# Attention with latent keys and values: where the four value products of a step stand in TensorE's order

## The chip, the cores and the metric

The kernel runs on one core of one Trainium2 chip. The metric is device time in microseconds (us) of one execution of the program; less is better. Engines are named as in the profile: TensorE is PE (PEld its weight loads), VectorE is DVE, ScalarE is ACT, GpSimd is POOL, SyncE is SP (SPq where it issues DMAs).

## The reference

x is (8, 512, 256), float32. One layer of attention with a latent for the queries and one for keys and values, then a mixture of experts; each is followed by a residual and a layer norm. Cut to what matters:

```python
q = (x @ wq_a_w + wq_a_b) @ wq_b_w + wq_b_b            # 16 heads, 128 + 64 (rope)
ckv = x @ wkv_a_w + wkv_a_b                            # 64 latent + 64 (rope)
kv = compressed_kv @ wkv_b_w + wkv_b_b                 # k_nope, v per head
scores = einsum('bqhd,bkhd->bhqk', qf, kf) / sqrt(128)
probs = softmax(scores)
out = einsum('bhqk,bkhd->bqhd', probs, v) @ wo_w + wo_b
x = layernorm(x + out)
x = layernorm(x + routed_and_shared_experts(x))        # top 6 of 8 gates, 6 experts, 2 shared units
```

## The kernel before

**Folding.** The key matrix is multiplied into the query weights and the value matrix into the output weights ahead of time, so that per head a query row of 128 (64 latent, 64 rope) meets one key array of 128 that all heads share, and probabilities meet the 64 latent values (`v_lat`). Scores, query projection and output projection work on pairs of high and low parts in the format fp32r (`q_hi`, `q_lo`, `k_hi`, `k_lo`, `g_hi`, `g_lo`); the value products work in float32.

**Steps.** The attention is walked in steps, one for each pair of heads: 8 batches of 8 pairs, 64 steps. "Step p" below is the step in which the scores of pair p (0 to 7) of its batch are made. It is a software pipeline written out by hand: in the step of pair S the other arguments of `step` are pairs before or after it, Q the next one (its query is projected), R the one before (its last turn and its inverse sums), T two before (value products), U three before (scaling), O four before (output projection), N five before (normalising, if O's batch is through). `walk` calls `step` on every engine in the same order; a loop over the batches has seven turns, the eighth batch stands behind it. Step 6 also makes the latents of the next batch (`latent`), step 7 turns its values (`values_turned`), steps 3 and 4 carry the residual, the statistics and the normalising of the batch before.

**A step on TensorE** (L486 to L557) has four blocks of scores, s0 to s3 (two query tiles of 128 by 512 keys each, six matmuls; a block is half a head). Between them stand project(O), query(Q, 2) behind s0; query(Q, 0) and values_of(T, 0) behind s1; query(Q, 1) and values_of(T, 1) behind s2; values_of(T, 2) and values_of(T, 3) behind s3. In the text q2, q0, q1 are the queries with c = 2, 0, 1 (two matmuls each, all into the one bank `q_bank`), and v0 to v3 the value products of key tiles 0 to 3 (L468: two products, one per head, of 512 columns, which show as four matmul records). Blocks k and k + 2 share a bank of scores, so s2 waits for the exponentials of block 0, and so on. q1 waits until VectorE has read q0's result (L436, `q_evac[0]`, released by L927); q0 waits for L921. v0 waits for the probabilities' regrouping and for the bank of the values to be read:

```python
if kt == 0:
    pe.wait_ge(pt_set[T.buf], T.moved)
    ...
    pe.wait_ge(u_raw_set, T.after(3))
```

**VectorE** (L976 to L1017) takes the row maximum of each block (L981). Behind block 0 it scales the values of U (L950), reads q2 (L921), turns block 3 of R in 32 by 32 squares (L936), inverts R's sums (L940) and turns those (L944, which waits for the stores of the inverse sums of the pair before to have landed); behind block 1 it reads q0 (L927) and turns block 0 of S; behind blocks 2 and 3 it turns blocks 1 and 2. The latents are read by L892 and L899 behind the turns of step 6; L909 and L915 make keys and values of the next batch in step 7.

**ScalarE** makes the exponentials (L764), reads q1 (L724) and casts the query (L728). **GpSimd** adds the rotated part (L1207, L1213), makes the low part of each half of the query (`q_lo`, L1202; s0 waits for half 0, s2 for half 1), the low part of the scaled values (L1197), and in step 4's tail normalises the rows (L1183 to L1186).

**SyncE** issues all DMAs from one queue, in order. For each pair `regroup` waits for the last turn of the pair, issues 16 DMAs that bring the turned probabilities to the partitions that the value products want (L325), then four stores of the inverse sums (L332), waits for those to land and issues two loads that spread them (L337). Once in a turn of the loop, behind the regroup of pair 3 and ahead of that of pair 4, it loads x (L357), waits for GpSimd's normalising and stores x1 (L345), and loads the next x (L351).

Of the kernel before, what the change touches and what calls it, by code (L numbers as in the profile page):

```python
# [47 lines left out]
def program(nc, t, out):  # L48
    ctx = ExitStack()
    with ctx:  # L50
# [351 lines left out]
        def _(pe):  # L402
# [12 lines left out]
            def latent(c, dst, L):  # L415

                if c == 0:
                    pe.wait_ge(xt_loaded, pe.snap(16 * L.b + 16))
                for d in range(DC):
                    mm = pe.matmul(dst[:], w_a[:, d, c], x_t[:, d], start=(d == 0), stop=(d == DC - 1))  # L420
                mm.then_inc(proj[c], 1)

            def values_turned(dst, V):

                for k in range(TT):
                    mm = pe.transpose(dst[:, k * P:(k + 1) * P], k_rope[:, k * P:(k + 1) * P], ident[:])
                mm.then_inc(v_turned, 1)

            def query(Q, c):
                if c == 2:  # L430

                    pe.wait_ge(q_evac[1], Q.n1)
                elif c == 0:
                    pe.wait_ge(rot_set, Q.n1)
                else:
                    pe.wait_ge(q_evac[0], Q.n1)  # L436
                for s in range(2):
                    mm = pe.matmul(q_bank[:], wq_split[:, Q.pair, s, c * P:(c + 1) * P], cq[:],  # L438
                                   start=(s == 0), stop=(s == 1))
                mm.then_inc(qproj[c], 1)  # L440

            def g_half(r):

                for h in range(8 * r, 8 * r + 8):
                    a = (h // 2) % 4
                    half = 64 * (h % 2)
                    mm = pe.matmul(z_bank[half:half + 64, a // 2, (a % 2) * DIM:(a % 2) * DIM + DIM], wv[:, h], wo[:, h],
                                   start=True, stop=True)
                mm.then_inc(g_made, 1)

            def bias_half(r):

                for h in range(8 * r, 8 * r + 8):
                    mm = pe.matmul(u_bank[:, 0:DIM], b_v[:, h:h + 1].to_broadcast([P, P]), wo[:, h], start=(h == 0), stop=(h == HEADS - 1))
                if r == 1:
                    mm.then_inc(g_made, 1)

            def values_of(T, kt):
                if kt == 0:

                    pe.wait_ge(pt_set[T.buf], T.moved)
                    if T.pair == 0:
                        pe.wait_ge(v_set, T.b1)

                    pe.wait_ge(u_raw_set, T.after(3))
                for h in range(2):
                    rhs = probs_t[:, T.buf].rearrange("p (i h t k c) -> p h k t i c", i=4, h=2, t=TT, k=TT)[:, h, kt]
                    mm = pe.matmul(u_bank[64 * h:64 * h + 64, :], v_lat[:, kt], rhs, start=(kt == 0), stop=(kt == TT - 1))  # L468
                if kt == TT - 1:
                    mm.then_inc(pv, 1)  # L470

            def project(O):
                pe.wait_ge(u_lo_set, O.n2)
                if O.pair == 0:

                    pe.wait_ge(z_set, O.b1)
                for q in range(TT):
                    cols = slice(q * P, (q + 1) * P)
                    dst = z_bank[:, q // 2, (q % 2) * DIM:(q % 2) * DIM + DIM]
                    end = O.pair == PAIRS - 1 and q % 2 == 1  # L480
                    pe.matmul(dst, u_hi[:, O.buf, cols], g_hi[:, O.pair], start=(O.pair == 0 and q % 2 == 0), stop=False)
                    pe.matmul(dst, u_hi[:, O.buf, cols], g_lo[:, O.pair], start=False, stop=False)
                    mm = pe.matmul(dst, u_lo[:, O.buf, cols], g_hi[:, O.pair], start=False, stop=end)
                mm.then_inc(o_done, 1)

            def step(S, Q, R, T, U, O, N, latents=None, values=None):  # L486
                for k in range(BLOCKS):

                    if k == 0:
                        pe.wait_ge(q_lo_set[0], S.n2)  # L490
                        if S.pair == 0:
                            pe.wait_ge(k_lo_set[0], S.b1)
                    if k == 2:
                        pe.wait_ge(q_lo_set[1], S.n2)
                        if S.pair == 0:
                            pe.wait_ge(k_lo_set[1], S.b1)

                    pe.wait_ge(exp_done[(k + 2) % BLOCKS], S.n1)
                    h = k // 2
                    for m in range(2):  # L500
                        qt = 2 * (k % 2) + m
                        cols = slice(qt * P, (qt + 1) * P)
                        dst = s_bank[k % 2][:, m]
                        pe.matmul(dst, q_hi[:, S.buf, h, cols], k_hi[:, h], start=True, stop=False)  # L504
                        pe.matmul(dst, q_hi[:, S.buf, h, cols], k_lo[:, h], start=False, stop=False)  # L505
                        mm = pe.matmul(dst, q_lo[:, S.buf, h, cols], k_hi[:, h], start=False, stop=True)  # L506
                    mm.then_inc(scores[k], 1)
                    if k == 0:
                        if O is not None:
                            project(O)  # L510
                        if Q is not None:
                            if Q.pair == 0:

                                pe.wait_ge(cq_set, Q.b1)
                                pe.wait_ge(k_read, pe.snap(2 * Q.b + 2))
                            if Q.pair == 1:
                                pe.wait_ge(v_next_set, Q.b1)
                            query(Q, 2)
                    if k == 1:
                        if Q is not None:  # L520
                            query(Q, 0)
                        if T is not None:
                            values_of(T, 0)
                    if k == 2:
                        if Q is not None:
                            query(Q, 1)
                        if T is not None:
                            values_of(T, 1)
                        if latents is not None:

                            pe.wait_ge(q_evac[1], Q.n2)
                            latent(0, q_bank, latents)
                    if k == 3:
                        if T is not None:
                            values_of(T, 2)
                            values_of(T, 3)
                        if latents is not None:

                            pe.wait_ge(cq_raw_set, latents.b1)
                            pe.wait_ge(k_read, pe.snap(2 * latents.b + 1))  # L540
                            latent(1, q_bank, latents)
                        if values is not None:

                            pe.wait_ge(q_evac[1], values.n2)
                            pe.wait_ge(k_full, values.b1)
                            values_turned(q_bank, values)
                    if O is None and S.pair < 2:
                        if k == 1:
                            if S.pair == 0:
                                pe.wait_ge(g_loaded, 16 * 4)  # L550
                            else:
                                pe.wait_ge(attn_w_set, 2)
                            g_half(S.pair)
                        if k == 2:
                            if S.pair == 0:
                                pe.wait_ge(v_next_set, 1)
                            bias_half(S.pair)  # L557
# [21 lines left out]
            def route(b, dst):  # L579
# [6 lines left out]
                mm.then_inc(routed, 1)  # L586

            items = walk(pe, step)

            pe.wait_ge(exp_done[2], BATCH * PAIRS + 1)  # L590
# [744 lines left out]
```

## Time and the profile before

| | |
|---|---|
| time, median of 3 runs | 1372.66 us (1368.68 to 1375.93) |
| profiled execution, its time | 1372.74 us |
| its span in the trace | 1370.9 us |
| TensorE busy | 1218.2 us (89% of the span) |
| VectorE busy | 1036.4 us (76%) |
| ScalarE busy | 699.3 us (51%) |
| GpSimd busy | 691.6 us (50%) |
| granted TensorE clock, mean | 0.96 of full speed |
| attention loop and its last batch, about | 52 to 1050 us of the span |

Busy time is the union of an engine's instructions. Matmuls are pipelined and a record covers the whole passage through the array, so records of one engine overlap and a busy TensorE need not be one at its peak. The first column of a timeline is the start of a row in us from the start of the span, the second its length; a row with x4 stands for four instructions in a row. What stands in brackets is the idle time of that engine just before it and what ended it.

### The profile page before, as it was taken

The numbers are of one execution on the slowest core, as the hardware profiler recorded it, in microseconds if no ns is written. First come the engines' busy times: TensorE is split into PE (matmuls) and PEld (weight loads), VectorE is DVE, ScalarE is ACT, GpSimd is POOL, SyncE is SP. The second block draws the span as 40 slices with busy tenths as digits, with TensorE's granted clock in tenths as the row PEclk, the third lists the DMA queues.
The fourth block names the chain that finished last, engine by engine and source line by source line (L and its number), as shares of the span: only waits on it lengthen the run. The fifth ranks groups of instructions, "written<-read, shape, count | busy, mean of one in ns | idle before, by whom it ended". The sixth has DMA issues, their size and how long they took to land.

```text
span 1370.9 us, 19129 instructions
## 1 busy us (share of the span) xinstructions
PE 1218.2 (89%) x5680; PEld 792.3 (58%) x5680; DVE 1036.4 (76%) x1382; ACT 699.3 (51%) x1582; POOL 691.6 (50%) x510
## 2 busy tenths in 40 slices
PE   5888998899799989998998999899875899999996
PEld 4644554455455545554544555455433788888885
DVE  2687988798798869887896989789744566666664
ACT  2555565465556545554554565455534354454542
POOL 1354565545655556574556556455623244444454
PEclk8899999999999999999999999999997899999998
DMA  6267676677767776776677667676774010011100
GB/s 242 58 144 176 152 169 161 172 167 171 184 146 172 166 184 143 177 184 159 150 177 187 149 159 180 161 167 159 194 189 131 31 48 30 32 46 46 46 32 31
DMA packets 77710, 187.38 MB, mean 137 GB/s; under 512 B 24680, under 2 KB 29168, under 8 KB 77040
## 3 DMA queue, kind: packets, MB, share of 16 engines
q1 hardware_dynamic: 77680, 187.02, 54.5%
q8 instruction: 14, 0.23, 0.1%
q14 instruction: 16, 0.13, 0.0%
HBM read 44.06 MB, written 8.65 MB: 38 GB/s over the span
## 4 chain that ended last, share of the span: by engine, by line
SPq 27%; PE 24%; DVE 18%; issue 12%; POOL 7%; DMA 6%; ACT 4%; POOLq 0%; DVEq 0%; ACTq 0%
SPq L325 23%; DVE arena L936 6%; PE s_bank L606 3%; PE s_bank L608 3%; PE s_bank L607 3%; DVE neg_max L981 3%; DMA inv_scratch<-inv_t 3%; SPq L332 2%; SPq L337 2%; POOL q_lo L1202 2%; DMA arena<-arena 2%; PE u_bank L468 2%; PE z_bank L623 1%; PE z_bank L625 1%; PE z_bank L624 1%
## 5 line engine op out<-in xcount | busy, mean ns | idle before, releaser
L764 ACT ACTIVATE arena<-s_bank,neg_max 128x512 f32<-128x512 f32 x512 | 347.4, 684 | 300.1 <-DVE neg_max L981 299.2
L981 DVE TENSOR_REDUCE neg_max<-s_bank 128x2 f32<-128x1024 f32 x256 | 308.6, 1205 | 85.1 <-PE s_bank L506 83.9
L936 DVE STREAM_TRANSPOSE arena<-arena 128x1024 f32<-128x1024 f32 x256 | 315.3, 1232 | 0.2
L468 PE MATMUL u_bank<-arena,v_lat 128*64 128x512 f32 x1024 | 271.7, 633 | 43.7 <-DMA arena<-arena 43.1
L1202 POOL TENSOR_TENSOR q_lo<-roped,q_hi 128x512 fp32r<-128x512 f32 x128 | 167.1, 1306 | 248.8 <-ACT q_hi L728 248.8
L504 PE MATMUL s_bank<-k_hi,q_hi 128*128 128x512 f32 x512 | 231.1, 451 | 35.8 <-POOL q_lo L1202 35.0
L504 PEld LDWEIGHTS s_bank<-k_hi,q_hi 128*128 128x128 f32 x512 | 98.3, 192 | 199.7 <-issue 113.9
L505 PE MATMUL s_bank<-k_lo,q_hi 128*128 128x512 f32 x512 | 205.1, 400 | 0.0
L506 PE MATMUL s_bank<-k_hi,q_lo 128*128 128x512 f32 x512 | 205.0, 400 | 0.0
L1241 POOL TENSOR_TENSOR u_lo<-arena,u_hi 128x512 fp32r<-128x512 f32 x64 | 90.4, 1412 | 166.3 <-ACT u_hi L829 165.4
L1207 POOL TENSOR_TENSOR roped<-roped,rot 64x512 f32<-64x512 f32 x64 | 81.9, 1280 | 150.3 <-DVE roped L927 150.3
L438 PE MATMUL q_bank<-cq,wq_split 128*128 128x512 f32 x384 | 129.9, 420 | 24.8 <-DVE v_next L915 10.9
L468 PEld LDWEIGHTS u_bank<-arena,v_lat 128*64 128x64 f32 x1024 | 58.3, 139 | 154.9 <-issue 102.9
L728 ACT CAST q_hi<-roped 128x512 fp32r<-128x512 f32 x128 | 79.0, 617 | 123.3 <-POOL roped L1213 118.8
L1197 POOL TENSOR_TENSOR u_lo<-u_raw,u_hi 128x512 fp32r<-128x512 f32 x64 | 81.6, 1274 | 82.4 <-ACT u_hi L746 82.4
L506 PEld LDWEIGHTS s_bank<-k_hi,q_lo 128*128 128x128 f32 x512 | 98.7, 193 | 23.3
L505 PEld LDWEIGHTS s_bank<-k_lo,q_hi 128*128 128x128 f32 x512 | 99.1, 194 | 17.8 <-issue 3.3
L1139 DVE SCALAR_TENSOR_TENSOR arena<-arena 128x512 f32<-128x512 f32 x64 | 52.2, 817 | 72.9 <-ACT arena L842 61.8
L764 ACT ACTIVATION_READ_ACCUMULATOR arena<-s_bank,neg_max 128x1 f32 x512 | 100.1, 195 | 0.0
L438 PEld LDWEIGHTS q_bank<-cq,wq_split 128*128 128x128 f32 x384 | 64.0, 193 | 58.5 <-DVE roped L927 20.8
L839 ACT ACTIVATE arena<-s_bank,b_pre 128x512 f32<-128x512 f32 x64 | 44.1, 689 | 95.1 <-PE s_bank L608 94.8
L1213 POOL TENSOR_TENSOR roped<-roped,rot 64x512 f32<-64x512 f32 x64 | 86.7, 1355 | 5.0
(147 smaller groups left out, 2156.9 us busy)
## 6 DMA issues: line engine op xcount, KB each, us to landing
arena<-arena SPq DMA_DIRECT2D x1024, 128.0 KB, 2.4
inv_b<-inv_scratch SPq DMA_DIRECT2D x128, 128.0 KB, 2.9
x_t<-in_xT SPq DMA_DIRECT2D x8, 512.0 KB, 5.2
x_b<-in_x SPq DMA_DIRECT2D x8, 512.0 KB, 4.2
inv_scratch<-inv_t SPq DMA_DIRECT2D x256, 1.0 KB
x_scratch<-z SPq DMA_DIRECT2D x8, 512.0 KB, 2.7
x_t<-x_scratch SPq DMA_DIRECT2D x8, 512.0 KB, 3.8
x_b<-x_scratch SPq DMA_DIRECT2D x8, 512.0 KB, 3.3
```

The lines of the kernel that those rows point to most:

```text
L325: sp.dma_start(probs_t[32 * g:32 * g + 32, S.buf, pi * 1024:(pi + 1) * 1024], turn_b[32 * pi:32 * pi + 32, S.buf, g * 1024:(g + 1) * 1024])\
L438: mm = pe.matmul(q_bank[:], wq_split[:, Q.pair, s, c * P:(c + 1) * P], cq[:], start=(s == 0), stop=(s == 1))
L468: mm = pe.matmul(u_bank[64 * h:64 * h + 64, :], v_lat[:, kt], rhs, start=(kt == 0), stop=(kt == TT - 1))
L504: pe.matmul(dst, q_hi[:, S.buf, h, cols], k_hi[:, h], start=True, stop=False)
L505: pe.matmul(dst, q_hi[:, S.buf, h, cols], k_lo[:, h], start=False, stop=False)
L506: mm = pe.matmul(dst, q_lo[:, S.buf, h, cols], k_hi[:, h], start=False, stop=True)
L764: e = act.activation(probs[:, k % 2, m * SEQ:(m + 1) * SEQ], s_bank[k % 2][:, m], ACT.Exp, bias=neg_max[:, S.buf, j:j + 1], accum_out=sums ...
L936: dve.transpose(rows[:, k // 2, 8 * (k % 2):8 * (k % 2) + 8], probs[:, k % 2].rearrange("p (a g c) -> p a g c", a=8, g=4)).then_inc(turned ...
L981: dve.tensor_reduce(neg_max[:, S.buf, 2 * k:2 * k + 2], s_bank[k % 2][:], AX.X, ALU.max, negate=True).then_inc(rowmax[k], 1)
L1202: pool.tensor_tensor(q_lo[:, Q.buf, h], roped[:, h], q_hi[:, Q.buf, h].bitcast(F32), ALU.subtract)\
L1213: pool.tensor_tensor(roped[RANK:P, 1], roped[RANK:P, 1], rot[RANK:P], ALU.add).then_inc(q_added[1], 1)
L1241: pool.tensor_tensor(h_lo[:, SLOT[u]], hidden[:, u % 2], h_hi[:, SLOT[u]].bitcast(F32), ALU.subtract)\
```

## The change

values_of(T, 0) leaves its place behind s1 and q0 and goes behind s2 and q1, directly ahead of values_of(T, 1). The order on TensorE in a step was s0, project, q2, s1, q0, v0, s2, q1, v1, s3, v2, v3; it becomes s0, project, q2, s1, q0, s2, q1, v0, v1, s3, v2, v3. The waits of v0 move with it. No other engine's program is edited, and what stands ahead of and behind the 64 steps is the same.

```diff
                     if k == 1:
                         if Q is not None:
                             query(Q, 0)
-                        if T is not None:
-                            values_of(T, 0)
                     if k == 2:
                         if Q is not None:
                             query(Q, 1)
                         if T is not None:
+                            values_of(T, 0)
                             values_of(T, 1)
                         if latents is not None:
```

## Rows read from the trace of the kernel before

**Rows 1.** SyncE's timeline over one turn: start us, us, engine line, xcount

```profile
606.82 0.38 SPq L345 DMA_DIRECT2D x_scratch<-z  x1
...
656.00 10.06 SPq L325 DMA_DIRECT2D arena<-arena  x16
...
726.21 0.38 SPq L357 DMA_DIRECT2D x_b<-in_x  x1
729.33 0.38 SPq L345 DMA_DIRECT2D x_scratch<-z  x1
```

**Rows 2.** GpSimd's timeline in step 4's tail

```profile
727.28 1.89 POOL L1186 TENSOR_TENSOR z<-z,rstd 128x1024 f32<-128x1024 f32 x1
```

**Rows 3.** List of waits, whole span: who waited for whom, us, times, longest

```profile
DVE inv_t L944 <- DMA inv_scratch<-inv_t: 56.1, 21, 5.7
...
PE u_bank L468 <- DMA arena<-arena: 43.1, 14, 5.3
```

**Rows 4.** Timeline of step 6 (pair 6), TensorE's rows, then VectorE's

```profile
621.66 1.97 PE L468 MATMUL u_bank<-arena,v_lat 128*64 128x512 f32 x4 [5.11 <-DMA arena<-arena]
623.57 0.80 PE L504 MATMUL s_bank<-k_hi,q_hi 128*128 128x512 f32 x1
...
627.02 1.08 PE L468 MATMUL u_bank<-arena,v_lat 128*64 128x512 f32 x4
628.03 1.99 PE L420 MATMUL q_bank<-x_t,w_a 128*128 128x512 f32 x4
...
622.26 0.21 DVE L944 STREAM_TRANSPOSE inv_t<-inv 128x32 f32<-128x32 f32 x1 [5.53 <-DMA inv_scratch<-inv_t]
...
623.49 0.74 DVE L927 SCALAR_TENSOR_TENSOR roped<-q_bank,b_q,rope 128x512 f32<-128x512 f32 x1
...
630.05 0.75 DVE L892 SCALAR_TENSOR_TENSOR lat<-q_bank,b_a,rope 64x512 f32<-64x512 f32 x1 [1.15 <-PE q_bank L420]
```

**Rows 5.** Timeline of step 0, VectorE's L927, then TensorE

```profile
657.48 0.74 DVE L927 SCALAR_TENSOR_TENSOR roped<-q_bank,b_q,rope 128x512 f32<-128x512 f32 x1
...
658.27 0.73 PE L438 MATMUL q_bank<-cq,wq_split 128*128 128x512 f32 x2
658.93 1.08 PE L468 MATMUL u_bank<-arena,v_lat 128*64 128x512 f32 x4
```

**Rows 6.** TensorE's timeline in the last batch, v2 and v3, then s0

```profile
995.50 1.94 PE L468 MATMUL u_bank<-arena,v_lat 128*64 128x512 f32 x8
997.36 0.50 PE L504 MATMUL s_bank<-k_hi,q_hi 128*128 128x512 f32 x1
```

**Rows 7.** Timeline of step 1: VectorE's L927, TensorE, VectorE

```profile
670.82 0.74 DVE L927 SCALAR_TENSOR_TENSOR roped<-q_bank,b_q,rope 128x512 f32<-128x512 f32 x1
...
673.29 0.51 PE L504 MATMUL s_bank<-k_hi,q_hi 128*128 128x512 f32 x1
...
674.86 1.94 PE L468 MATMUL u_bank<-arena,v_lat 128*64 128x512 f32 x8
677.21 0.50 PE L504 MATMUL s_bank<-k_hi,q_hi 128*128 128x512 f32 x1 [0.42 <-POOL q_lo L1202]
...
678.90 1.23 DVE L981 TENSOR_REDUCE neg_max<-s_bank 128x2 f32<-128x1024 f32 x1 [1.57 <-PE s_bank L506]
```

**Rows 8.** VectorE's timeline in step 3

```profile
696.68 0.21 DVE L944 STREAM_TRANSPOSE inv_t<-inv 128x32 f32<-128x32 f32 x1 [0.60 <-DMA inv_scratch<-inv_t]
```

**Rows 9.** Timeline of step 7: TensorE's q1, VectorE's row maximum of block 3

```profile
642.75 0.73 PE L438 MATMUL q_bank<-cq,wq_split 128*128 128x512 f32 x2
...
646.60 1.21 DVE L981 TENSOR_REDUCE neg_max<-s_bank 128x2 f32<-128x1024 f32 x1
```

**Rows 10.** Busy time by stretch behind the stall; third number from the end: granted clock

```profile
621.60:624.00 2.40, 2.34 (x5) 0.73 (x6) 1.74 (x3) 0.39 (x1) 0.00 (x0) 0.50 0.09 34
...
626.30:628.00 1.70, 1.70 (x7) 0.53 (x5) 1.47 (x2) 0.87 (x2) 0.00 (x0) 0.90 0.92 210
```

**Rows 11.** TensorE's timeline, q1 in the next turn's step 6

```profile
748.28 1.05 PE L438 MATMUL q_bank<-cq,wq_split 128*128 128x512 f32 x2
```

## The prediction

> **What bounds the kernel now.** I read the shares of the page first (in the table above): TensorE is busy 89% of the span and VectorE 76%. TensorE being busy is not yet TensorE being the bound, so I went to SyncE's timeline over one batch of the attention loop, the two stores of x1 being its marks. They lie 729.33 - 606.82 = 122.5 us apart, and the loop has seven such turns. One regroup is 16 DMA issues, 10.06 us of SyncE's time; with the issues for the inverse sums and the landing that SyncE waits for, five regroups take 726.21 - 656.00 = 70.2 us, 14.0 us each [rows 1]. A step of the other engines takes less, 670.82 - 657.48 = 13.3 us from one L927 to the next [rows 5, 7]. So the obvious reading is a kernel held by SyncE. It is not, and this is the place to be careful: after the last regroup of the batch SyncE is done at 726.21 + 0.38 = 726.6 and then waits until GpSimd's normalising ends at 727.28 + 1.89 = 729.2 [rows 1, 2]. GpSimd gets there by way of the steps' own chain (VectorE, ScalarE, GpSimd, TensorE), so that chain, and not SyncE, sets the 122.5 us from step 6 to step 4 of the next batch; SyncE sets it only from the x1 store to the stall in step 6.
>
> That stall is what the change speaks to. The list of waits has TensorE idle 43.1 us in 14 waits for the regrouped probabilities, and beside it VectorE idle 56.1 us in 21 waits of L944 for the stores of the inverse sums [rows 3]. In the timeline of step 6 they are the same moment: TensorE's v0 (values_of with kt = 0) waits 5.11 us and starts at 621.66, and VectorE's L944 waits 5.53 us and starts at 622.26 [rows 4]. Both hang on the same late regroup, and VectorE's is the later of the two. The change can touch only the first.
>
> **What the change does to the order.** Per step TensorE now does s2 (scores of block 2), q1 (query with c = 1), v0, v1, s3, instead of v0, s2, q1, v1, s3. Nothing is added or removed: the same 4 matmul records of v0, the same wait for 16 DMAs, the same increments; SyncE's, ScalarE's, VectorE's and GpSimd's programs are untouched. What moves is one wait (regrouped probabilities, u_raw) and 1.0 us of TensorE work, past s2 and past q1. The point is q1. It writes the one query bank, so it waits for L927 on VectorE, which stands behind L944 and a row maximum. In the kernel before v0 and s2 fill the time until L927 is done; afterwards only s2 does. v0 then comes behind a wait that it used to hide. Queued behind the waiting q1 are v0, v1, s3, v2, v3 and the next step's s0; VectorE waits for s3 and s0 with its row maxima (L981) and for v3 with L950, and ScalarE's exponentials wait for the maxima. SyncE's next regroup waits for VectorE's last transpose, after the maximum on s0. Of SyncE's queue nothing is moved.
>
> **Ordinary steps (0, 1, 2).** From the start of L927 to q1, where q1 waits for it, 0.79 us (657.48 to 658.27); from q1 to the next group 0.66 us (658.27 to 658.93) [rows 5]. Two groups of value products in a row, followed at once by scores, take 997.36 - 995.50 = 1.86 us [rows 6]. s3 to v2 takes 674.86 - 673.29 = 1.57 us [rows 7]. So after the change, in step 1, the next step's s0 can start at 670.82 + 0.79 + 0.66 + 1.86 (v0, v1) + 1.57 + 1.86 (v2, v3) = 677.56. It started at 677.21, and 0.42 us of its lead was a wait for GpSimd's q_lo [rows 7]. That slack of 0.42 us is the cover that hid TensorE; the 0.77 us by which TensorE arrives later than it did eats it and leaves +0.35 us. VectorE's row maximum follows s0 directly (1.69 us later, idle before [rows 7]), so the step grows by that. Steps 0 and 2 repeat the pattern: 3 x 0.35 = +1.05 us. Of this VectorE gets 0.60 us back in step 3, where L944 waits that long for a store on SyncE's own schedule [rows 8]: +0.45 us net. Bounds: 0 if SyncE's 14.0 us hides it, 3 x 1.01 us if a whole group like v0 (628.03 - 627.02 [rows 4]) comes bare. I take the row sum, as every term is measured inside this loop.
>
> **Steps 3, 4, 5: nothing.** In step 3 VectorE has the residual and the statistics on top and TensorE waits longer for q_lo; in step 4 the x1 path leaves the steps' chain through GpSimd before the next s0; in step 5 the later arrival falls into the wait of 5.53 us. If that cover went, each would cost the same 0.35 us.
>
> **Step 7.** q1 starts at 642.75 and the row maximum of block 3 (behind s3) at 646.60 [rows 9]. Afterwards it can start at 642.75 + 0.66 + 1.86 + 1.69 = 646.96: +0.36 us, on VectorE, which is without idle time here up to the next step. Bounds 0 and 1.0 us.
>
> **Step 6, the stall.** s2 moves into the wait (it could start near 616.5), which is the gain that one expects. But VectorE cannot take its row maximum for block 1 before L944, 622.26, and L927 starts at 623.49 [rows 4] as before. q1 thus starts at 623.49 + 0.79 = 624.28, and TensorE has then been idle longer than the 5.11 us of before (since s2, about 618.0: 6.2 us). The clock is at 0.50 of full speed, the lower level of 1.2 GHz, from 621.6 on and mean 0.90 in 626.3 to 628.0 [rows 10]. At that level a v group takes 623.57 - 621.66 = 1.91 us [rows 4], and q1's pair shows 1.05 us against 0.73 us [rows 5, 11], so about 0.95 us of queue. The latent products, next in line, can start at 624.28 + 0.95 + 2 x 1.91 = 629.05 instead of 628.03 [rows 4]: +1.02 us, and some of them may still run at the lower level, which doubles that part: I add 0.2 us. VectorE is idle for them (L892 starts 2.02 us after they start [rows 4]), and behind L892 stands everything to the next row maximum, so +1.2 us goes through. Block 2's row maximum comes 1.15 us earlier, and buys nothing, because L892 is later. Bounds: -1.2 us (below, clock high) and +1.7 us (the latents wholly at the lower clock).
>
> Here the Trainium skill points the other way (TensorE: Matmul & The Clock Gate, "HAM oscillation — how this bites in real kernels"): it advises doing more of the matmul work ahead of a wait for a DMA, so that the array stays warm. By it step 6 would give time back; it is the second rival below, and the trace speaks against it so far as the new gap is the longer one.
>
> **The sum.** Per turn 1.2 + 0.36 + 0.45 = 2.0 us; seven turns, 14 us. Outside them SyncE's issues set the pace (ramp and last batch): nothing. The profiled execution took 1372.74 us (span 1370.9 and 1.8 around it), as good as the median of 1372.66. 1372.7 + 14 = 1386.7; I say 1386.5 us.
>
> **Rivals.**
> (a) The wait removed pays: the other side. If VectorE's L944 were not bound to the same late regroup, s2 and q1 (623.57 to 627.02 now [rows 4], 3.45 us) would leave the path in step 6: -3.45 + 0.36 + 0.45 = -2.6 us a turn, 1354 us. For it: 43.1 us of waits that the move can shorten. Against: L944 ends its wait 0.6 us after v0 in the row. It decides if L944's wait ends more than some 3 us before the landing of the probabilities. Chance 0.06.
> (b) The clock stays high through step 6, as s2 splits the gap: the latents start at 624.28 + 0.66 + 1.86 = 626.80, -1.2 us; with the other terms -0.4 us a turn, 1370 us. Against: 6.2 us idle instead of 5.11. Chance 0.07.
> (c) SyncE's 14.0 us hides the ordinary steps and step 7; the stall term alone, 7 x 1.2: 1381 us. For it: 14.0 exceeds 13.3 + 0.35. Against: SyncE waits at 726.6. Chance 0.10.
> (d) v0 comes bare, 1.01 us in steps 7, 0, 1, 2 and 4, with 1.2 in step 6 and 0.6 back: 5.7 us a turn, 1412 us. It needs the slack before s0 to vanish. Chance 0.06.
> The forecast has 0.71; its own range is 1379 to 1395.
>
> **How the numbers follow.** (a), (b) and (d) together are 0.19, and lie outside; the range goes from 1374 to 1398, so that (c), step 6 at its upper bound and half of the bound of the ordinary steps are inside. What a measurement can tell from no change is 0.5%, 6.9 us, so slower begins at 1379.6. Faster: (a), 0.06. Within 0.5%: (b) and about half of the low flank of (c) and of the forecast, 0.07 + 0.06 = 0.13. Slower: 0.81.
>
> **What would show it.** In the profile after: the x1 stores 124.5 us apart instead of 122.5; q1 (L438) waiting for L927 in every ordinary step, and TensorE idle there some 0.8 us; the waits of L468 for DMA nearly gone, those of L944 as large as before less the 0.6 us one; s0 no longer waiting for q_lo in steps 0 to 2; in step 6 the latents starting 6.8 us after L944 (now 5.8). If L944's wait shrinks with L468's, (a) is true; if the granted clock is 1.00 behind the gap, (b). The forecast is wrong if a path that I hold to be covered, SyncE's above all, in fact carries the turn.

## The result and the profile after

The changed kernel takes 1387.05 us, median of 4 runs (1384.61 to 1389.59); the kernel before took 1373.95 us beside it (1368.68 to 1375.93). The ratio is 1.0105, 95% interval 1.0081 to 1.0128: slower, by 11 to 18 us. The profiled execution took 1384.61 us, span 1382.7, 11.9 us over that of before.

The page after, engine totals and two groups of its part 5:

```profile
PE 1198.9 (87%) x5680; PEld 797.2 (58%) x5680; DVE 1032.5 (75%) x1382; ACT 701.7 (51%) x1582; POOL 690.8 (50%) x510
...
L438 PE MATMUL q_bank<-cq,wq_split 128*128 128x512 f32 x384 | 134.2, 431 | 121.3 <-DVE roped L926 106.1
L504 PE MATMUL s_bank<-k_hi,q_hi 128*128 128x512 f32 x512 | 220.6, 431 | 8.9 <-POOL q_lo L1201 7.8
```

The list of waits after (line numbers behind the edit are one lower):

```profile
PE q_bank L438 <- DVE roped L926: 106.1, 62, 6.5
...
DVE inv_t L943 <- DMA inv_scratch<-inv_t: 47.8, 14, 5.6
...
PE u_bank L468 <- DMA arena<-arena: 3.2, 2, 2.5
```

The wait that the change speaks to is gone: 43.1 us in 14 waits [rows 3] became 3.2 us in 2. Read alone, that row would be a success. But TensorE now stands longer in another place, 106.1 us in 62 waits at the query products (5.7 to 6.5 us of it in step 6 of each of the six turns below, about 1 us in most other steps), and VectorE's wait for the stores of the inverse sums stayed: 5.6 us at the longest (5.7 before), 14 times instead of 21.

SyncE's timeline, the two marks of the turn after:

```profile
614.19 0.38 SPq L345 DMA_DIRECT2D x_scratch<-z  x1
...
737.80 0.38 SPq L345 DMA_DIRECT2D x_scratch<-z  x1
```

These two are 123.6 us apart (122.5 before [rows 1]); the six such distances that lie wholly in the loop have a mean of 124.2 us after and 122.4 before, +1.8 us a turn.

To see in which steps it grows, I took the distance in us from VectorE's row maximum of block 0 to that of the next step, here in the turn that begins near 640 us:

```
step            7      0      1      2      3      4      5
before        15.46  13.24  13.31  13.32  15.91  13.22  14.04
after         15.63  13.62  13.71  13.72  15.44  13.55  13.74
```

Step 7 is 15.45 us after in the other turns; the rest repeats within 0.2 us. Over the six turns steps 0 to 5 together grow by 0.64 us, step 7 by nothing, and step 6 (not in the table) by 1.19 us, from 23.80 to 24.99. Step 1 after, TensorE, then VectorE:

```profile
679.74 0.74 PE L438 MATMUL q_bank<-cq,wq_split 128*128 128x512 f32 x2 [0.96 <-DVE roped L926]
680.41 1.94 PE L468 MATMUL u_bank<-arena,v_lat 128*64 128x512 f32 x8
...
685.73 0.50 PE L504 MATMUL s_bank<-k_hi,q_hi 128*128 128x512 f32 x1
...
678.95 0.74 DVE L926 SCALAR_TENSOR_TENSOR roped<-q_bank,b_q,rope 128x512 f32<-128x512 f32 x1
...
687.42 1.23 DVE L980 TENSOR_REDUCE neg_max<-s_bank 128x2 f32<-128x1024 f32 x1 [1.08 <-PE s_bank L506]
```

q1 waits 0.96 us for L926 while v0, which needs nothing, stands behind it. From L926 to the next step's s0 it is now 685.73 - 678.95 = 6.78 us, against 677.21 - 670.82 = 6.39 us [rows 7]; s0 comes without a wait for q_lo.

Step 6 after, in the turn at 504 us, TensorE, then VectorE:

```profile
506.74 1.22 PE L438 MATMUL q_bank<-cq,wq_split 128*128 128x512 f32 x2 [6.32 <-DVE roped L926]
507.89 3.68 PE L468 MATMUL u_bank<-arena,v_lat 128*64 128x512 f32 x8
511.50 2.36 PE L420 MATMUL q_bank<-x_t,w_a 128*128 128x512 f32 x4
...
504.71 0.21 DVE L943 STREAM_TRANSPOSE inv_t<-inv 128x32 f32<-128x32 f32 x1 [5.49 <-DMA inv_scratch<-inv_t]
...
505.94 0.74 DVE L926 SCALAR_TENSOR_TENSOR roped<-q_bank,b_q,rope 128x512 f32<-128x512 f32 x1
...
513.90 0.76 DVE L891 SCALAR_TENSOR_TENSOR lat<-q_bank,b_a,rope 64x512 f32<-64x512 f32 x1 [3.81 <-PE q_bank L420]
```

TensorE is idle 6.32 us in one piece, its value products take 3.68 us at the lower clock (1.94 in step 1), and the latents start 6.79 us behind L943 (5.77 before [rows 4]). In the next turn the clock was back sooner, and the value products took 3.06 us:

```profile
631.73 1.22 PE L438 MATMUL q_bank<-cq,wq_split 128*128 128x512 f32 x2 [6.39 <-DVE roped L926]
632.88 3.06 PE L468 MATMUL u_bank<-arena,v_lat 128*64 128x512 f32 x8
635.87 1.98 PE L420 MATMUL q_bank<-x_t,w_a 128*128 128x512 f32 x4
```

Busy time by stretch in these two turns (the second number is TensorE's busy time, the third from the end the granted clock; 0.50 is the lower level of 1.2 GHz):

```profile
507.90:511.50 3.60, 3.60 (x9) 0.76 (x9) 2.19 (x2) 2.64 (x6) 0.62 (x2) 0.50 0.96 217
...
625.40:628.30 2.90, 0.00 (x0) 0.00 (x0) 0.00 (x0) 0.00 (x0) 0.00 (x0) 1.00 0.79 178
628.40:631.70 3.30, 0.00 (x0) 0.00 (x0) 2.00 (x4) 0.65 (x2) 0.00 (x0) 0.50 0.15 32
633.00:635.80 2.80, 2.80 (x8) 0.65 (x8) 2.08 (x2) 2.51 (x6) 0.03 (x1) 0.61 0.89 209
```

TensorE does nothing in the two middle rows, and the clock falls between them: here it falls within the idle piece, as in all six turns of this kernel.

From L943 (L944 before) to the next step's row maximum of block 0, the six loop turns before took 13.7 to 14.9 us, mean 14.5; after they took 14.7 us twice and 16.0 to 16.6 four times, mean 15.75.

### The profile page after: what moved, and what is told of

The parts are those of the page before. It is cut to its first block, busy times and chain, and to the rows that moved or that the text cites. A ratio compares the mean times of both kernels' runs of the same rounds, so it can differ in the third digit from the quotient of the medians.

```text
span 1382.7 us, 19129 instructions
## 1 busy us (share of the span) xinstructions
PE 1198.9 (87%) x5680; PEld 797.2 (58%) x5680; DVE 1032.5 (75%) x1382; ACT 701.7 (51%) x1582; POOL 690.8 (50%) x510
## 4 chain that ended last, share of the span: by engine, by line
PE 38%; DVE 17%; issue 14%; SPq 13%; POOL 10%; DMA 3%; ACT 3%; DVEq 0%; POOLq 0%; ACTq 0%
SPq L325 10%; PE u_bank L468 8%; DVE arena L935 5%; PE s_bank L605 3%; PE s_bank L607 3%; PE s_bank L606 3%; DVE roped L926 3%; PE q_bank L438 3%; PE s_bank L504 2%; POOL q_lo L1201 2%; DVE rot L920 2%; DMA inv_scratch<-inv_t 2%; PE q_bank L420 2%; POOL roped L1212 2%; PE s_bank L505 2%
## 5 line engine op out<-in xcount | busy, mean ns | idle before, releaser
L1201 POOL TENSOR_TENSOR q_lo<-roped,q_hi 128x512 fp32r<-128x512 f32 x128 | 165.6, 1294 | 253.9 <-ACT q_hi L727 253.9
L468 PE MATMUL u_bank<-arena,v_lat 128*64 128x512 f32 x1024 | 260.5, 632 | 3.2 <-DMA arena<-arena 3.2
L438 PE MATMUL q_bank<-cq,wq_split 128*128 128x512 f32 x384 | 134.2, 431 | 121.3 <-DVE roped L926 106.1
L504 PE MATMUL s_bank<-k_hi,q_hi 128*128 128x512 f32 x512 | 220.6, 431 | 8.9 <-POOL q_lo L1201 7.8
L506 PE MATMUL s_bank<-k_hi,q_lo 128*128 128x512 f32 x512 | 201.6, 394 | 0.0
L1206 POOL TENSOR_TENSOR roped<-roped,rot 64x512 f32<-64x512 f32 x64 | 81.9, 1279 | 153.1 <-DVE roped L926 153.1
L468 PEld LDWEIGHTS u_bank<-arena,v_lat 128*64 128x64 f32 x1024 | 64.7, 141 | 130.9 <-issue 127.2
L506 PEld LDWEIGHTS s_bank<-k_hi,q_lo 128*128 128x128 f32 x512 | 96.8, 189 | 22.6
L1210 POOL TENSOR_TENSOR roped<-roped,rope 64x512 f32<-64x512 f32 x64 | 82.6, 1290 | 9.2
```

The costliest lines, as they stand in the source:

```text
L1201: pool.tensor_tensor(q_lo[:, Q.buf, h], roped[:, h], q_hi[:, Q.buf, h].bitcast(F32), ALU.subtract)\
```

## The experiments

Every kernel is compared with the kernel before on its own chip (1371.9, 1371.94 and 1373.84 us in the three sets). Unless said otherwise, "step 6" is here the time from L944 to the next row maximum of block 0. The code is cut to what matters.

**The change again, beside the experiments.**

> The changed kernel once more, beside the others of this call, to see how much of the difference between its 1387 us and the sum of its two parts (step 6 alone +5.5, all other steps alone +4.2) is the clock in step 6, which differs from run to run: 1384 to 1387 us; its steps 0 to 2 again 13.6 to 13.7 us.

1384.59 us, ratio 1.0102 (1.0083 to 1.0121); steps 0 to 2 are as in the first profile, and step 6 is again 14.7 us in two turns and 16.0 to 16.7 us in four.

**Only step 6, and all but step 6.** The edit is shown against the kernel before. The condition in the second kernel is the opposite.

```
-                        if T is not None:
+                        if T is not None and T.pair != 4:
                             values_of(T, 0)
...
                             query(Q, 1)
                         if T is not None:
+                            if T.pair == 4:
+                                values_of(T, 0)
                             values_of(T, 1)
```

> The change made in step 6 of each batch alone (value products of pair 4), the order of before in all other steps. My theory: steps 0 to 2 as before (13.2 to 13.3 us), step 3 keeps its 0.6 us wait, and only step 6 grows, by 0 to 2 us a turn as the clock falls, mean 1.2: about 1381 us. A rival, that step 6 gains from the DMA wait that is filled and ordinary steps cost it all: under 1372 us.

1377.43 us, 1.0036 (1.0022 to 1.0049). Steps 0 to 2 are 13.22, 13.34, 13.32 us, as before; step 6 is 14.7 us once and 16.0 to 16.7 in five turns.

> The change made in all steps but step 6. My theory: steps 0 to 2 grow by 0.4 us each, step 3 gives back 0.55, step 7 nothing: +0.6 us a turn, about 1378 us; TensorE's wait for the DMA in step 6 stays 5 us. The rival that SyncE's 14.0 us per regroup hides the ordinary steps: no change against before, 1374 us.

1376.1 us, 1.0023 (1.0012 to 1.0035). Steps 0 to 2 are 13.61, 13.72, 13.71 us, step 3 15.44, step 7 15.45 (unchanged); step 6 is 14.3 to 15.2 us, and the wait for the regrouped probabilities is back with 38.1 us in 9.

Each part costs what its steps show: both halves are there, and the step-6 half is the larger. The two medians add to 0.59%, though, and the whole is 1.02%, more apart than the intervals allow. In the traced executions the x1 stores give +1.42 and +0.85 us a turn for the parts and +1.83 and +2.11 for the whole, which adds up; but both of those executions were among the slowest of their kernels (1380.41 against a median of 1377.43, 1378.79 against 1376.10). The longer step 6 came in five of six turns of the first part's trace and in four of six in both traces of the whole; the other executions have no trace, so what the missing 0.4% is isn't settled.

**v0 ahead of q1.** s2, v0, q1, v1: the place of the wait moves behind s2 as in the change, and only the order around q1 differs. The edit is shown against the changed kernel.

```
                     if k == 2:
+                        if T is not None:
+                            values_of(T, 0)
                         if Q is not None:
                             query(Q, 1)
                         if T is not None:
-                            values_of(T, 0)
                             values_of(T, 1)
```

> v0 behind the scores of block 2 as in the changed kernel, but ahead of q1: s1, q0, s2, v0, q1, v1, s3. My theory (what costs is that q1's wait for VectorE no longer has v0 ahead of it to fill it): steps 0 to 2 return to the 13.2, 13.3, 13.3 us of the kernel before (changed kernel: 13.62, 13.72, 13.71), TensorE's waits for L927 fall from 106 us to under 20, and in step 6 the block 2 scores still run inside the stall, so the latents start about 1 us sooner than in the kernel before: 1366 us, ratio to before about 0.995. The rival that the cost comes from moving block 2's scores ahead of the first value products: steps stay at 13.7 and the time at the changed kernel's, 1386 us.

1373.36 us, 1.0008 (0.9996 to 1.0019). All the loss is gone, but there is no gain where 1366 us was expected. Step 1 in it, TensorE:

```profile
669.71 1.08 PE L468 MATMUL u_bank<-arena,v_lat 128*64 128x512 f32 x4
670.73 0.73 PE L438 MATMUL q_bank<-cq,wq_split 128*128 128x512 f32 x2
671.39 1.08 PE L468 MATMUL u_bank<-arena,v_lat 128*64 128x512 f32 x4
...
676.33 0.50 PE L504 MATMUL s_bank<-k_hi,q_hi 128*128 128x512 f32 x1 [0.41 <-POOL q_lo L1202]
```

v0 fills the wait for L927 (21.9 us in the whole list, 106.1 in the changed kernel), and the slack of 0.41 us before s0 is back; steps 0 to 2 take 13.23, 13.33 and 13.32 us. So the +0.4 us of a step is v0 standing behind q1. Step 6 in it:

```profile
620.65 1.32 PE L468 MATMUL u_bank<-arena,v_lat 128*64 128x512 f32 x4 [3.67 <-DMA arena<-arena]
623.34 1.22 PE L438 MATMUL q_bank<-cq,wq_split 128*128 128x512 f32 x2 [1.36 <-DVE roped L927]
624.49 1.98 PE L468 MATMUL u_bank<-arena,v_lat 128*64 128x512 f32 x4
626.39 2.85 PE L420 MATMUL q_bank<-x_t,w_a 128*128 128x512 f32 x4
```

and its clock by stretch:

```profile
618.00:620.00 2.00, 0.00 (x0) 0.00 (x0) 0.00 (x0) 0.00 (x0) 0.00 (x0) 1.00 0.70 158
620.00:622.00 2.00, 1.32 (x4) 0.20 (x4) 0.69 (x2) 0.00 (x0) 0.00 (x0) 0.84 0.00 0
...
624.00:626.00 2.00, 2.00 (x6) 0.30 (x4) 2.00 (x3) 1.22 (x4) 0.63 (x1) 0.50 0.90 234
```

The latents start 5.09 us behind L944 as planned, but take 2.85 us instead of 1.98. In this turn the full clock lasts through the idle piece and falls once v0 has begun; q1 and v1 run at 1.2 GHz, and so does the first part of the latents. In two of the six turns v0 ran wholly at the lower clock, in the other four it had part or all of the full one; q1's pair took 1.22 us in all six. Step 6 is 14.7 to 14.9 us in every turn, no better than before.

**Block 2's scores again, four and five times.** In step 6 of the changed kernel s2 is computed 4 times (the result is the same), then 5 times; this keeps TensorE at work in the wait and changes no order.

```
-                    for m in range(2):
+                    again = 3 if k == 2 and T is not None and T.pair == 4 else 0
+                    for m in [0, 1] * again + [0, 1]:
```

> The changed kernel, in whose step 6 the six matmuls of block 2's scores are done four times over (three times for nothing, into the same bank, ahead of the real ones), so that TensorE is idle some 2 us there in place of 6.3. If the lower clock behind the stall is what makes step 6 longer: q1, v0, v1 and the latents run at the full clock, the latents start 4.5 us behind L943 in place of 6.2 to 6.8, step 6 is at most 1.2 us shorter than in the kernel before, and the time falls from 1387 to about 1370 us. If the clock has no part in it: the time stays at 1387 us.

1373.77 us, 1.001 (0.9996 to 1.0024), 4 us above what was expected. Step 6 is 13.4 us in two turns and 14.8 us in four, where the clock still fell.

> As the run with block 2's scores four times over in step 6, but five times, which leaves TensorE idle some 1.3 us ahead of q1. If the lower clock is the whole of what makes step 6 longer: from L943 to the next step's first row maximum 13.4 us in every turn (four times over: 13.4 in some, 14.8 in others; changed kernel 14.7 to 16.6): 1370 us or a little less. If something else in step 6 matters, some turns stay above 14.

1369.75 us, 0.9988 (0.9973 to 1.0003). Step 6 of it, and its clock:

```profile
624.04 0.73 PE L438 MATMUL q_bank<-cq,wq_split 128*128 128x512 f32 x2 [1.23 <-DVE roped L927]
624.70 1.94 PE L468 MATMUL u_bank<-arena,v_lat 128*64 128x512 f32 x8
626.57 1.99 PE L420 MATMUL q_bank<-x_t,w_a 128*128 128x512 f32 x4
```

```profile
622.00:624.00 2.00, 0.82 (x4) 0.35 (x2) 1.99 (x4) 0.64 (x2) 0.00 (x0) 1.00 0.23 57
624.00:626.00 2.00, 1.96 (x8) 0.78 (x10) 2.00 (x2) 1.50 (x5) 1.27 (x1) 1.00 0.78 234
```

Step 6 is 13.36 to 13.38 us in each of the six turns: 15.75 - 13.37 = 2.4 us a turn, six times 14.3 us, and the time fell by 14.8 us beside the changed kernel. So keeping TensorE at work in the wait gives back the whole loss of the change, though steps 0 to 2 keep their 0.4 us each. The Trainium skill (TensorE: Matmul & The Clock Gate, "HAM oscillation — how this bites in real kernels") advises doing more of the matmul work ahead of a DMA wait. These runs agree in direction: with 5.5 us more of work ahead of q1, whose wait goes back to L944's wait for the stores, the clock stayed up. With s2 alone (1.4 us) moved ahead of v0's wait, as in the kernel with v0 ahead of q1, it still fell.

**A second buffer for the inverse sums.** This frees VectorE's L944 from the late store. It is run with the order before, with that of the change, and with v0 ahead of q1. L944 then waits for the stores of the pair before the last; the stores read the buffer of their own pair.

```
-        inv_t = sb("inv_t", [P, 32])
+        inv_t = sb("inv_t", [P, 2, 32])
...
-                    dve.wait_ge(inv_stored, S.count("stored", S.b * 512 + 64 * S.pair))
-                dve.transpose(inv_t[:], inv[:]).then_inc(inv_turned, 1)
+                    dve.wait_ge(inv_stored, S.count("stored", S.b * 512 + 64 * S.pair - 64))
+                dve.transpose(inv_t[:, S.buf], inv[:]).then_inc(inv_turned, 1)
```

> The kernel before with two buffers for the turned inverse sums (by the parity of the pair), so that L944 waits for the stores of the pair before last in place of those of the last one. VectorE's wait of 5.5 us in step 6 goes, TensorE's wait for the probabilities stays. My theory: with the old order nothing more than the 0.6 us of step 3 can be had, since TensorE does not give block 2's scores before the DMA has landed: 1368 us, ratio 0.997. If instead VectorE's wait alone carried the stall: some 3 us a turn less, about 1352 us.

1367.21 us, 0.9963 (0.995 to 0.9975), as expected. The gain is mostly step 3, from row maximum to row maximum 15.42 us instead of 15.98; step 6, taken in the same way, is 23.7 us (23.8 before).

> The changed kernel with the same two buffers. If the change buys nothing in step 6 only because VectorE hangs on the same late regroup, it must buy something here: block 2's scores, q1 and VectorE's work on them run inside the DMA wait, the latents start 2.5 to 4.5 us sooner than in the kernel before, SyncE's next wait for a turn shrinks by up to 3 us: 1357 us, faster than the old order with two buffers by about 10 us, where with one buffer it is slower by 13. A rival, that the order of the value products is worse whatever VectorE waits for: 1380 us or more.

1359.81 us, 0.9907 (0.9885 to 0.9929). With the same second buffer the changed order is now 7.4 us faster than the old one (the intervals don't touch): the sign has turned. VectorE in step 6, in the turn that begins near 363 us, with the order before:

```profile
372.03 1.25 DVE L936 STREAM_TRANSPOSE arena<-arena 128x1024 f32<-128x1024 f32 x1 [2.51 <-DMA arena<-arena]
376.14 1.23 DVE L981 TENSOR_REDUCE neg_max<-s_bank 128x2 f32<-128x1024 f32 x1 [2.87 <-PE s_bank L506]
```

and with that of the change:

```profile
371.63 1.25 DVE L935 STREAM_TRANSPOSE arena<-arena 128x1024 f32<-128x1024 f32 x1 [2.48 <-DMA arena<-arena]
372.80 1.19 DVE L980 TENSOR_REDUCE neg_max<-s_bank 128x2 f32<-128x1024 f32 x1
```

VectorE waits 2.5 us in both, now at its turn of the probabilities. But with the old order it then waits another 2.87 us for block 2, which was stuck behind v0; with the new one block 2 is ready. The wait for block 2 is 2.9 to 3.7 us in all six turns with the old order and absent in all six with the new one. The turn shown is the best of the new order's six: in the other five the clock still fell, and VectorE then waits 1.7 to 3.3 us for the latents. From row maximum to row maximum step 6 is 21.8 us on average. This is the gain that the change is after, and it was there to be had only without L944's wait. Steps 0 to 2 cost their 0.4 us all the same (13.55, 13.70, 13.61).

> v0 behind block 2's scores but ahead of q1, with two buffers for the turned inverse sums. Ordinary steps at 13.2 to 13.3 us as in the old order; in step 6 block 2's scores run inside the DMA wait and so does VectorE's work on them, q1 only behind v0. Between the two others with two buffers in step 6, better than both in the ordinary steps: 1355 to 1362 us.

1355.47 us, 0.9867 (0.9853 to 0.9882), as expected: steps 0 to 2 are back at 13.16, 13.33 and 13.22 us, and step 6, from row maximum to row maximum, lies between the two others at 22.6 us.

**x1 later on SyncE.** One more regroup and the load of x_t go ahead of the wait for x1, so that the probabilities of step 6 come sooner.

```
                 sp.wait_ge(z_set, made)
                 sp.dma_start(x_b[:], t["x"][nb]).then_inc(x_loaded, 16)
+                if more:
+                    x_next(made)
+                regroup(Item(sp, nb, 4))
                 x1_out(b, made)
```

> The kernel before, with SyncE's queue in another order: the regroup of pair 4 (and the load of the next x) ahead of the wait for GpSimd and the store of x1, in place of behind them. If the stall in step 6 is only the lateness of that regroup, TensorE's and VectorE's waits of 5 us there both go, step 6 falls from 23 to 24 us to about 17.5, a turn takes about 116 us in place of 122.4: about 1330 us. If the stall has another source (the steps' chain), the time stays near 1372 us.

1349.04 us, 0.9823 (0.9807 to 0.984), where 1330 us was expected. The old order with this SyncE program gains 25 us, so the late regroup is a large part of what step 6 costs; but in the loop waits of 0.5 to 3.4 us remain at VectorE's turn of the inverse sums, since SyncE goes from one regroup to the next at 14 us each and the one for step 6 still starts late.

> The changed kernel with SyncE's queue in that same order. With no stall there is no lower clock in step 6 and nothing for the change to fill; left are the 0.4 us of TensorE that q1's wait uncovers in each ordinary step. My theory: slower than the old order with the same queue by 0.4 us in four to five steps a turn, as far as SyncE's 14.0 us per regroup does not hide it: 1330 to 1342 us, above the run with the old order by 0 to 12 us.

1365.94 us, 0.9935 (0.9912 to 0.9958): 17 us over the old order with the same SyncE program, more than the 0 to 12 expected. Steps 0 to 2 keep their 0.4 us (13.62, 13.73, 13.71), and step 6 is 14.8 to 16.5 us where the old order takes 13.4 to 14.6. The expectation held that without the stall the clock would stay up; it falls in all six turns, even after a short idle piece:

```profile
496.64 0.73 PE L448 MATMUL q_bank<-cq,wq_split 128*128 128x512 f32 x2 [1.79 <-DVE roped L936]
497.30 3.00 PE L478 MATMUL u_bank<-arena,v_lat 128*64 128x512 f32 x8
500.23 2.57 PE L430 MATMUL q_bank<-x_t,w_a 128*128 128x512 f32 x4
```

q1's 0.73 us is at the full clock, and what follows it is not.

> All three together: SyncE's queue with the regroup of pair 4 first, two buffers for the turned inverse sums, v0 ahead of q1 and behind block 2's scores. If SyncE's issues are then the bound (8 x 14.0 us and three more DMAs, about 114.5 us a turn), the order on TensorE no longer shows: 1320 to 1330 us.

1334.86 us, 0.9735 (0.9711 to 0.9759): v0 ahead of q1, the second buffer and the later x1 together beat both kernels, 39 us under the one before, though 5 us over what was expected. SyncE's waits in it:

```profile
SPq L325 <- DVE arena L946: 42.9, 5, 39.6
```

One of these is 39.6 us long, ahead of the loop's steady part; the other four hold 3.3 us together. The regroups follow one another at 14.0 us, and a turn takes 115.1 to 117.7 us, of which eight regroups are 8 x 14.0 = 112 us. Here SyncE is the bound, which it was not before. The old order with the same two changes was not run, so whether the order on TensorE still matters there stays open.

## Why the prediction was right, and where a term missed

**The total.** 1386.5 us was predicted and 1387.05 measured; 2.0 us a turn stood against 1.83 in the profile. The mechanism held: VectorE's wait stays, q1's wait loses its cover, and step 6 grows. That the sum came so close is partly luck. Of the 1.83 us step 6 has 1.19 (1.2 forecast), steps 0 to 5 have 0.64 (0.45) and step 7 has none (0.36). Of the 11.9 us between the two profiled executions six turns hold 11.0; the way to the first x1 store holds 0.14, where the sum had a seventh 2.0, and the last batch 0.74, where it had nothing. The medians lie 13.1 us apart, nearer to the 14 of the sum than the traces.

**Step 6, +1.2 us.** The size is right, partly by luck. As forecast, VectorE's wait at L944 stayed at 5.5 us, TensorE's idle piece became 6.3 us (6.2), and the latents start 6.8 us behind L943 in three turns of six; over the six turns L891 comes 8.69 us behind L943 on average, against 7.66 before, +1.0 us (+1.2 forecast). That this "goes through" to the next row maximum as it is was the weak link. Behind L891 two instructions of VectorE changed in duration: L894 takes 1.02 us on average instead of 1.69, and L901 0.68 us in two turns and 1.25 to 1.73 in four, where before (L902) it was 0.68 in all. Together with waits that makes 14.7 us in the two turns with the short L901 and 16.0 to 16.6 in the other four, above my upper bound of 14.5 + 1.7 in the longest. L901 in the turn at 380 us, VectorE, then GpSimd:

```profile
394.47 1.73 DVE L901 TENSOR_TENSOR k_rope<-k_rope,lat 64x512 f32<-64x512 f32 x1
...
394.36 1.30 POOL L1201 TENSOR_TENSOR q_lo<-roped,q_hi 128x512 fp32r<-128x512 f32 x1 [3.88 <-ACT q_hi L727]
```

and in the turn at 629 us:

```profile
643.85 0.68 DVE L901 TENSOR_TENSOR k_rope<-k_rope,lat 64x512 f32<-64x512 f32 x1
...
643.92 1.77 POOL L1201 TENSOR_TENSOR q_lo<-roped,q_hi 128x512 fp32r<-128x512 f32 x1 [3.87 <-ACT q_hi L727]
```

Whichever of the two starts first keeps its short time, and the other is longer by about what the first has left: 0.11 us behind GpSimd, with 1.19 us of its instruction left, L901 pays 1.05 us. In the six turns before and the six after, L895, L894 and L901 start thirteen times while a GpSimd instruction has 0.6 us or more left, and each time take longer by that rest less 0.13 to 0.15 us (a profile's spans on GpSimd are rough). The Trainium skill (SBUF — State Buffer, "SBUF: two separate sides") describes this as an exclusive lock between VectorE, in an instruction with two SBUF inputs, and GpSimd, which the first to start holds for its whole instruction; the rows agree. So latents that come 0.2 us later can cost a turn 1.2 us, and that, with where the clock comes back, is why the turns split. With s2 five times L902 is back at 0.68 us in all six turns, so the 2.4 us that a turn gained there hold this as well as the clock.

**Steps 0, 1 and 2, +0.35 us each.** Measured +0.38 to 0.40. v0 stands behind q1, q1 behind L926, as stated; TensorE idles 0.96 us there (0.8 forecast). With v0 put ahead of q1 the steps are at 13.23, 13.33, 13.32 us again. That SyncE would hide it, rival (c), is wrong: the part without step 6 costs 0.23%.

**Step 3, -0.60 us.** Measured -0.47 in the turn of the table and -0.54 on average. The waits of before were 0.60 to 0.80 us there, 0.67 on average, and they are gone; the 0.13 us between the two is then the step's own growth, where the forecast had none.

**Steps 4 and 5, nothing.** Together that holds, singly it doesn't: step 4 grows by 0.33 us and step 5 shrinks by 0.30, so the first is given back one step later. Which wait or instruction gives it back stays open.

**Step 7, +0.36 us: the term that missed.** Block 3's row maximum did come later, as worked out: 654.73 - 650.49 = 4.24 us behind q1, and 4.21 was the sum. But the step didn't grow (15.46 and 15.45 us in most turns; the 0.17 us more of the turn in the table lie ahead of q1). VectorE, after:

```profile
654.73 1.22 DVE L980 TENSOR_REDUCE neg_max<-s_bank 128x2 f32<-128x1024 f32 x1 [0.31 <-PE s_bank L506]
...
657.13 2.59 DVE L908 SCALAR_TENSOR_TENSOR k_lo<-k_rope,k_hi 64x512 fp32r<-64x512 f32 x2
```

and before:

```profile
649.00 2.98 DVE L909 SCALAR_TENSOR_TENSOR k_lo<-k_rope,k_hi 64x512 fp32r<-64x512 f32 x2
```

The pair took 2.59 us instead of 2.98, and the 0.39 us pay for the delay. It is the same lock: GpSimd's instruction that stands in the way ends at

```profile
656.19 1.28 POOL L1210 TENSOR_TENSOR roped<-roped,rope 64x512 f32<-64x512 f32 x1
```

657.47 us, 0.34 us behind L908's start, and in the kernel before at

```profile
648.44 1.29 POOL L1211 TENSOR_TENSOR roped<-roped,rope 64x512 f32<-64x512 f32 x1
```

649.73 us, 0.73 us behind L909's start. The difference is the 0.39 us. I took "without idle time" to mean that a delay is passed on in full; but part of the busy time was a wait for GpSimd, which doesn't show as idle, and it covered the delay.

**The rivals.** (a), the wait removed pays, was the other side, and its sign came true as soon as L944's wait was taken away, which is the condition that its working named; its size did not, 7.4 us between the two orders instead of some 18. (b), the clock staying high, was true in no turn of the changed kernel, and in the six turns with s2 five times, where the latents start 4.56 us behind L944 (4.54 by its sum). (c) is answered above. (d) didn't happen.

## What to carry to other kernels

Before a wait on one engine's list is moved, look whether another engine stands at the same moment for the same cause: put the two ends side by side in the timeline (here 0.6 us apart). An instruction that needs nothing is cover for the one that waits; moved behind it in the same queue (the MATMULs "stay in program order", the Trainium skill, TensorE: Matmul & The Clock Gate, "Step-by-step: what each phase is for", and every TensorE row here does so) it was a cost of 0.4 us in each of steps 0 to 2 here. And remove the shared cause first, then order the rest: the same reordering was +1.0% alone and -0.5% behind a second buffer.

## What the runs showed of the hardware that was not expected

- Where the granted clock falls differs. In all six turns of the changed kernel it fell within the idle piece. With v0 ahead of q1 it fell after v0 had begun in four turns of six: after 3.67 us idle v0 ran in 1.32 us (it takes 1.08 us at the full clock and 1.98 at the lower), and q1 and v1 at the lower level. With the later x1, after 1.79 us idle, q1 took 0.73 us at the full clock and the 8 records of value products 3.00 us instead of 1.94. So the lower clock is to be looked for in the idle piece and behind it.
- With 5.5 us more of matmul work in the wait, the granted clock was 1.00 through step 6 in all six loop turns; with 4.1 us more in two of six.
- Some of VectorE's busy time is a wait. L894 (L895 before) and L901 (L902) take longer by about the rest of the GpSimd instruction that started before them, 0.68 or 0.69 us alone and up to 1.8 beside it; the pair at L908 (L909) changed by 0.39 us with a rest that changed by 0.39 us; and GpSimd's L1201 takes 1.77 us instead of 1.30 when VectorE is first.
